# Order of the input loads in a fused transformer block: two parts of x ahead of the second part of the modulation's matrix

## The edit

In SyncE's list the loads of groups 2 and 3 of x are issued before the second part of `wmod` and no longer behind it. Nothing else differs: the same transfers, the same bytes, and the same list on every other engine.

```diff
             for i, v in enumerate((bq, bk, bv)):
                 sp.dma_start(brow[:, i, :], v.rearrange("(a d) -> a d", a=1)).then_inc(brow_in, 16)
-            load_x(1)
+            for g in range(1, 4):
+                load_x(g)
             sp.dma_start(wmod_s[:, 2 * D:], wmod[:, 2 * D:]).then_inc(wmod_b_in, 16)
-            for g in range(2, GROUPS):
+            for g in range(4, GROUPS):
                 load_x(g)
             sp.dma_start(w_raw[:, 3, :], Wd).then_inc(wd_in, 16)
```

## The computation

```python
mod = (_silu(c) @ wmod).reshape(4, 6, 1, -1)
sa, ca, ga, sb, cb, gb = (mod[:, i] for i in range(6))
ga = (2 * (ga >= 0) - 1) * jnp.maximum(jnp.abs(ga), 0.25)   # gb alike
h = _layernorm(x) * (1 + ca) + sa
# attention: linear, 16 heads of 8, q and k through elu + 1, then Wd, + h, layernorm
x = x + ga * attn(h, Wq, bq, Wk, bk, Wv, bv, Wd, bd, gamma, beta)
h = _layernorm(x) * (1 + cb) + sb
# ffn: W_exp (128 x 512), 9 butterfly stages, gelu, 9 stages, W_con (512 x 128)
x = x + gb * ffn(h, W_exp, b_exp, up_weights, up_bias, down_weights, W_con, b_con, down_bias)
```

## The kernel as it stood

| | |
|---|---|
| time, median of 3 runs | 139.12 us (138.93 to 139.29) |
| the profiled execution: its time, its span | 140.0 us, 138.0 us |
| busy: TensorE matmul | 127.5 us (92%) |
| busy: VectorE, ScalarE, GpSimd | 94.6, 96.4, 95.0 us (69%, 70%, 69%) |
| chain that ended last | TensorE 79%, ScalarE 6%, DMA 4%, SyncE's queue 4%, issue 2%, VectorE 1% |
| loads of x: 8 of 256 KB | median 5.2 us from issue to landing |
| second part of `wmod`: 256 KB | 3.5 us from issue to landing |

### One profiled run, no edit

The page is one execution under the profiler, slowest core; times in us unless marked ns, Lnnn a source line. Parts: engine busy times, 40 slices in busy tenths (PEclk is TensorE's granted clock), DMA queues, the critical chain, the costliest instruction groups (busy, mean ns, idle before and its releaser), DMA issues.

```text
span 138.0 us, 2492 instructions
## 1 busy us (share of the span) xinstructions
PE 127.5 (92%) x744; PEld 97.4 (71%) x744; DVE 94.6 (69%) x343; ACT 96.4 (70%) x194; POOL 95.0 (69%) x143
## 2 busy tenths in 40 slices
PE   0696899999999998998999999999999999999990
PEld 0472698788788697977488496695794848759390
DVE  4869794895999999868999989693967506200102
ACT  4123769888949958998798856978786896453610
POOL 7586588635878999398999999997995792700000
PEclk9999999999999999999999999999999999999999
DMA  4798013000610000000000200200013002020202
GB/s 129 217 300 237 15 12 86 5 0 3 196 36 0 5 0 2 0 0 0 5 0 0 76 0 0 83 0 0 2 43 113 0 0 76 0 81 0 76 0 76
DMA packets 7324, 6.46 MB, mean 47 GB/s; under 512 B 2654, under 2 KB 4876, under 8 KB 7312
## 3 DMA queue, kind: packets, MB, share of 16 engines
q1 hardware_dynamic: 7160, 6.18, 14.3%
q10 hardware_dynamic: 152, 0.13, 0.3%
HBM read 4.21 MB, written 2.11 MB: 46 GB/s over the span
## 4 chain that ended last, share of the span: by engine, by line
PE 79%; ACT 6%; DMA 4%; SPq 4%; issue 2%; DVE 1%; ACTq 0%
PE bank L1325 22%; PE bank L1307 20%; PE bank L1187 9%; DMA q<-in_L_attn_Wd_dram 4%; PE bank L1252 4%; PE bank L1287 4%; PE bank L1199 3%; SPq L339 2%; PE bank L1279 2%; PE bank L1295 2%; PE bank L1231 2%; PE bank L1176 2%; PE bank L1321 2%; ACT e L638 2%; PE bank L1366 1%
## 5 line engine op out<-in xcount | busy, mean ns | idle before, releaser
L1325 PE MATMUL bank<-w_down_g,act 128*128 128x128 f32 x256 | 32.0, 278 | 0.0
L1325 PEld LDWEIGHTS bank<-w_down_g,act 128*128 128x128 f32 x256 | 29.9, 192 | 2.3 <-issue 1.6
L1307 PE MATMUL bank<-h3T,w_up 128*128 128x512 f32 x64 | 29.3, 593 | 0.0
L694 ACT ACTIVATE act<-bank,b_up 128x512 f32<-128x512 f32 x32 | 21.3, 681 | 7.7 <-PE bank L1307 7.7
L968 DVE TENSOR_TENSOR x<-bank,x 128x512 f32<-128x512 f32 x8 | 5.5, 686 | 21.3 <-PE bank L1325 21.3
L1307 PEld LDWEIGHTS bank<-h3T,w_up 128*128 128x128 f32 x64 | 11.3, 191 | 10.0 <-issue 10.0
L675 ACT ACTIVATE n<-x,nb,rs 128x128 f32<-128x128 f32 x32 | 13.1, 484 | 2.4 <-POOL nb L466 2.4
L415 POOL TENSOR_TENSOR n<-n,rep 128x512 f32<-128x512 f32 x8 | 10.2, 1276 | 5.3 <-PE bank L1199 5.3
L663 ACT ACTIVATE nh<-hs,nb,rs 128x128 f32<-128x128 f32 x32 | 13.1, 487 | 0.5 <-POOL nb L458 0.5
L625 ACT ACTIVATE n<-x,nb,rs 128x128 f32<-128x128 f32 x28 | 11.6, 486 | 2.4 <-POOL nb L444 2.4
L463 POOL TENSOR_TENSOR rs<-ve,power 128x4 f32<-128x4 f32 x8 | 8.8, 1097 | 6.4 <-DVE ve L964 6.2
(11 more groups left out here) (153 smaller groups left out, 257.5 us busy)
## 6 DMA issues: line engine op xcount, KB each, us to landing
x<-L_attn_input_tensor_dram SPq DMA_DIRECT2D x8, 256.0 KB, 5.2
out_dram<-x SPq DMA_DIRECT2D x8, 256.0 KB, 2.0
rep<-rows_dram SPq DMA_DIRECT2D x4, 192.0 KB, 3.3
wmod_s<-in_L_wmod_dram SPq DMA_DIRECT2D x1, 256.0 KB, 3.5
q<-in_L_ffn_W_exp_dram SPq DMA_DIRECT2D x1, 256.0 KB, 2.9
wcon_s<-in_L_ffn_W_con_dram SPq DMA_DIRECT2D x1, 256.0 KB, 2.6
wmod_s<-in_L_wmod_dram ACTq DMA_DIRECT2D x1, 128.0 KB, 2.7
q<-in_L_attn_Wq_dram SPq DMA_DIRECT2D x1, 64.0 KB, 2.5
```

The source lines that it names most:

```text
L694: sc_e.activation(act[:, g % 2, c, :], bank[2 + u % 3][:, :], ACT.Gelu, bias=b_up[:, c:c + 1]).then_inc(gelu_done, 1)
L1307: pe.matmul(bank[2 + u % 3][:, :], w_up[:, c, :], h3T[:, g % 2, :], start=True, stop=True).then_inc(up_mm, 1)
L1325: ins = pe.matmul(to[:, t * P:(t + 1) * P], act[:, g % 2, c, t * P:(t + 1) * P], w_down_g[:, g // 2, c, :], start=False, stop=(c == CH - 1 ...
```

## Timing with the edit

New time over old: 1.0158, so slower.

| | before | after |
|---|---|---|
| time, median | 139.03 us (138.77 to 139.29, 4 runs) | 141.12 us (140.69 to 141.97, 4 runs) |
| the profiled execution's span | 138.0 us | 140.1 us (its time 141.97 us) |
| busy TensorE | 127.5 us (92%) | 128.2 us (91%) |

The ratio is 1.0158 (95% interval 1.0104 to 1.0213): the change makes the kernel 2.1 us slower. Both profiled executions were long ones of their kernel: 140.0 us before, against a highest timed run of 139.29, and 141.97 after, the longest of the four.

What follows compares the result with a forecast made beforehand. TensorE was taken to bound the kernel (busy 92%); modulation2 about 2.0 us later, less some 1.1 of slack, leaves 0.8 to 1.1, up to half returned by the faster rate: 139.9 us, range 139.1 to 140.9.

Steps and rivals of the forecast that it cites:

- the direction: Whole kernel: slower, chance 0.70; within 0.3% 0.22, faster 0.08.
- the size: Whole kernel: 139.9 us predicted, range 139.1 to 140.9.
- The mechanism: TensorE's list from modulation2 to the transpose of Wd: modulation2 starts about 2.0 us later, the transpose at 14.2 to 14.6.
- The two sizes: Before the transpose of Wd: about 4.9 us of serial work from modulation2's start, and some 1.1 us of slack.
- The reason given for the 1.1: At the transpose of Wd: its own transfer released it at 13.46 and stays put, so slack takes some 1.1 us.
- That the delay would stay to the end: Behind the transpose of Wd: TensorE has hardly any idle time, so most of the remaining 0.8 to 1.1 us reaches the end.
- The landing, the term that was mis-sized: Second part of modulation2's matrix: lands where the fourth part of x landed, 9.3 to 9.7 us, instead of 7.51.
- That half of the delay might be given back by TensorE's rate: Early TensorE products: if the faster rate comes at the same moment, up to half of the delay is returned.
- That the parts of x would come 0.9 to 1.4 us sooner: VectorE's wait for parts 3 and 4 of x, until 8.88: they arrive about 0.9 to 1.4 us sooner, little usable.
- 0.8 to 1.1, less a part given back: Net delay at the transpose of Wd after slack, 0.8 to 1.1 us, of which up to half may be returned.
- the predicted range: Whole changed kernel: 139.1 to 140.9 us.

## Looking back

### Why the prediction had the direction right and the size wrong

The main cause of the loss: the second part of the modulation's matrix came 3.0 us later (TensorE took it up at 10.54 us in place of 7.51), and TensorE, whose list has a fixed order, stood still for 2.29 us although the next item, the bias product, had its inputs; behind it waited the bias copy, VectorE's addition and the transpose of Wd, which started at 15.31 in place of 13.46. With the order of loads of the kernel before and only that wait added, the kernel took 141.82 us against 139.15; with the changed order of loads and the bias product put ahead of the wait it took 139.69, which the measurement does not tell from the kernel before (ratio 1.0028, interval 0.9988 to 1.0067). The second run fills the wait with 1.6 us of TensorE's own work and also frees the copy and the addition; by itself it does not say which of the two counts. But after the change TensorE worked through all but 0.28 us of the 4.77 between the landing and the transpose of Wd, so the copy and the addition held it up for no more than that.

- *The mechanism.* The prediction said that the swap would delay modulation2, that about 4.9 us of work in series stand between the landing and the transpose of Wd, and that about 1.1 us of the delay would vanish in the time in which that transpose waited for its own transfer anyway. The two sizes held: 15.31 - 10.54 is 4.77 us, and of 3.03 us of later landing 1.85 reached the transpose, so 1.18 vanished. The reason given for the 1.1 held only in part: before the change TensorE waited 0.31 us for the transfer of Wd, and 0.79 for the first normalised group, which the prediction does not name as a wait of TensorE. Its size came out because it was got by subtraction, which takes both together. After the change both were gone, and TensorE waited 0.28 for VectorE's addition.
- *That the delay would stay to the end.* It held: from the second projection of q and k the remaining time was 117.8 to 117.9 us in all six profiles, whatever had happened before.
- *The landing, the term that was mis-sized.* The prediction gave the matrix the landing that the fourth part of x had had, 9.3 to 9.7 us. In the profile it was taken up at 10.54, 0.84 us past the end of that range. The bytes ahead of it were the same; what the runs show to be wrong is that one landing from one trace was taken as fixed (whether the matrix also lands later on average stays open, see below). In six profiles the fourth large load landed 4.2 to 5.6 us after its issue, at 9.1 to 10.5 us, and both orders of the loads cover nearly that whole width (a part of x 4.4 to 5.6, the matrix 4.2 to 5.6). Before the change the load in fourth place had a margin: it landed at 9.54, VectorE came to it at about 9.70 (half-way through the eight statistics that began at 8.88 and took 1.64), and TensorE had 0.31 us more in hand ahead of the transpose of Wd. After it, the landing itself sets the time. The Trainium skill, DMA: Bandwidth & Descriptors, section "Why a DMA increments its semaphore by 16 and not by 1", states that a DMA "runs on up to 16 SDMA engines that finish independently, and the semaphore counts them"; a landing would then be that of the last share, which suits the spread, though no row here tells the shares apart.
- *That half of the delay might be given back by TensorE's rate.* This failed. It assumed that the early slower rate ends at the same moment as before. TensorE doubled its rate later than before, during the first projection of q and k in both kernels: the transpose of Wd to the second projection took 6.99 us after the change and 6.65 before, so 0.34 us was added and nothing returned. The granted clock reads 1.00 (2.4 GHz) in both kernels there, while equal products took 1.62 us early and 0.81 later.
- *That the parts of x would come 0.9 to 1.4 us sooner.* The third landed at about 7.3 us, 1.5 sooner than before (8.84); the fourth was taken up at 9.84, where before it had landed at 9.54, so for that part it failed. It bought nothing, as the prediction had said: the normalised group was made from 11.50 on (11.31 before), and TensorE was not done with the bias product until 13.98.

The sum as it came out in the two profiles: 1.85 us of later start and 0.34 of longer slow rate, 2.2 us, against 2.1 us between the two spans. The prediction had 0.8 to 1.1, less a part given back. How the 2.1 us between the medians divide into landing and rate is not shown, since the other runs have no landings on record and the four runs after the change span 138.7 to 140.1 us.

What stays open: whether the matrix in fourth place lands later on average than a part of x does. The kernel of before with TensorE waiting for the fourth part of x, the landing that the prediction had lent to the matrix, took 140.24 us, inside the predicted range; the changed kernel took 141.12. Their ratios, 1.0054 (1.0017 to 1.0091) and 1.0158 (1.0104 to 1.0213), do not overlap, which speaks for a later landing. But the ten runs of the first go from 139.08 to 142.12 us, past the slowest of the changed kernel (141.97), the two kernels were timed at different times against their own references, and single profiles of either order cover nearly the same range of landings.

### What to carry to other kernels

Before a load is moved back, look at what stands behind its user in an engine's fixed list, not only at the user: modulation2's result was not urgent here, but the bias product behind it, which had its inputs, stood still with it. A cheap repair is to let work that has its inputs go ahead of the wait: that one swap took the time with the changed loads from 141.12 to 139.69 us (each against 139.0 to 139.2). And when a change puts a transfer on the path that was off it before, give its landing the width that several traces show, here 1.4 us, and not the one figure of one trace.

### What the runs showed of the hardware that was not expected

TensorE's early slow rate did not end at a fixed time, nor at a fixed place in the work: in the kernel after, the eight products ahead of the first projection were slow to the last (1.71 us from 18.68) and so was part of the projection; with the bias product moved ahead the same eight took 1.31, and the projection, from 17.62, was fast from its start (0.86). Measured from the transpose of Wd, the same instructions up to the second projection took 5.97 to 6.99 us in six profiles. It was shortest with the wait filled with other products (5.97) and with the bias product moved into the wait (6.01); but of the three profiles with TensorE idle for 2.3 to 2.5 us, one took 6.26 and two 6.94 and 6.99, so idle time alone does not order them. The granted clock of the profile does not show this phase. A line of the kernel after, by stretches (stretch, length, then busy time of TensorE's matmuls and of its weight loads, VectorE, ScalarE, GpSimd, then granted clock, DMA share and GB/s):

```profile
16.00:18.00 2.00, 1.79 (x4) 1.11 (x5) 1.66 (x14) 2.00 (x6) 0.32 (x1) 1.00 0.13 20
```

The product that took 1.62 us lies in this stretch, at a granted 1.00 (2.4 GHz); the same product took 0.81 later. The Trainium skill, TensorE: Matmul & The Clock Gate, Part 1: The HAM clock gate, warns that the start at the slower rate is "run-variable", the same kernel differing from run to run. The six profiles, 1.0 us from the shortest to the longest, suit that, but each is of another kernel, so no run here shows it for one.
